# Row normalisation moved within ScalarE's step, first loads reordered, query norms applied in a later stage

**Profile.** The page is one execution under the profiler, slowest core; times in us unless marked ns, Lnnn a source line. Parts: engine busy times, 40 slices in busy tenths (PEclk is TensorE's granted clock), DMA queues, the critical chain, the costliest instruction groups (busy, mean ns, idle before and its releaser), DMA issues. The chain is left out here.

```text
span 1290.3 us, 29452 instructions
## 1 busy us (share of the span) xinstructions
PE 1127.5 (87%) x9711; PEld 900.8 (70%) x9711; DVE 950.6 (74%) x2168; ACT 725.8 (56%) x1662; POOL 707.1 (55%) x708
## 2 busy tenths in 40 slices
PE   5888888888949998988989898864999998999993
PEld 4656656656637776766767676653999997998993
DVE  6777777777847987888788887763567675777763
ACT  3444444444538775656656565523666665666662
POOL 3877777777847676766767766540023131132133
PEclk9999999999969998989999998975999998999997
DMA  3212112111141111111111112313023232233200
GB/s 112 77 63 64 61 61 64 61 62 59 33 56 31 35 42 42 41 43 36 42 44 41 41 40 52 111 39 106 33 80 104 57 106 83 57 95 98 65 15 15
DMA packets 70672, 76.41 MB, mean 59 GB/s; under 512 B 30079, under 2 KB 59878, under 8 KB 70477
## 3 DMA queue, kind: packets, MB, share of 16 engines
q1 hardware_dynamic: 42904, 55.55, 14.6%
q0 software_dynamic: 26688, 18.67, 6.2%
q10 hardware_dynamic: 1008, 1.29, 0.4%
HBM read 42.22 MB, written 35.80 MB: 60 GB/s over the span
## 5 line engine op out<-in xcount | busy, mean ns | idle before, releaser
L865 ACT ACTIVATE sq<-p_sel 128x500 f32<-128x500 f32 (+1 forms) x425 | 227.2, 577 | 97.4 <-PE p_sel L944 94.6
L1338 POOL DMA_INDIRECT out<-res,token x64 | 98.7, 1542 | 312.1 <-DVE res L1511 297.5
L332 POOL TENSOR_TENSOR feat<-qk_ext 125x544 f32<-125x544 f32 x150 | 178.8, 1222 | 34.3 <-ACT qk_ext L368 34.3
L944 PE MATMUL p_sel<-q_hlT,sel 128*128 128x250 f32 x800 | 179.4, 328 | 13.0 <-ACT sq L865 12.9
L944 PEld LDWEIGHTS p_sel<-q_hlT,sel 128*128 128x128 f32 x800 | 125.4, 196 | 54.3 <-ACT sq L865 33.4
L1456 DVE TENSOR_TENSOR h_lo<-h,h_hi 128x492 fp32r<-128x492 f32 x128 | 85.0, 668 | 103.6 <-ACT h_hi L1364 99.0
L1435 PE MATMUL p_o<-w_hi,h_hi 128*123 128x256 f32 x512 | 146.6, 286 | 5.0 <-DVE h_lo L1456 4.9
L1435 PE MATMUL p_o<-w_hi,h_lo 128*123 128x256 f32 x512 | 144.3, 282 | 0.0
L1435 PE MATMUL p_o<-w_lo,h_hi 128*123 128x256 f32 x512 | 144.2, 282 | 0.0
L500 PE MATMUL p_acc<-feat,v 125*32 125x512 f32 x800 | 105.1, 597 | 30.9 <-POOL kv L339 30.9
L1360 ACT ACTIVATE h<-p_h,b_now 128x492 f32<-128x492 f32 x128 | 85.2, 666 | 77.2 <-PE p_h L1412 67.9
(11 more groups left out here) (215 smaller groups left out, 2953.0 us busy)
## 6 DMA issues: line engine op xcount, KB each, us to landing
q_all<-in_w SPq DMA_DIRECT2D x16, 1024.0 KB, 9.6
slots<-blank SPq DMA_DIRECT2D x24, 334.4 KB
slot_rows<-slots SPq DMA_DIRECT2D x16, 501.6 KB
table<-t_st SPq DMA_DIRECT2D x50, 127.0 KB
x_all<-in_x SPq DMA_DIRECT2D x50, 125.0 KB
out<-row SPq DMA_DIRECT2D x25, 250.0 KB
out<-res,token POOLq DMA_INDIRECT x64, 5.2
q_all<-in_b SPq DMA_DIRECT2D x1, 984.0 KB
```

Source lines behind the costliest of these rows:

```text
L332: pool.tensor_tensor(products(u, h, h + 1), held_k(u, h, h + 1), shifted_k(u, h, h + 1), ALU.mult).then_inc(s_kkp, 1)
L865: act.activation(o, p_sel[k % 3][:, 0:n], ACT.Square).then_inc(s_sqd, 1)
L944: mm = pe.matmul(bank[:, c * NP:(c + 1) * NP], sel[:, (head % 2) * CH + ch, :], q_hlT[:, p, head // 2, :], start=True, stop=True)
L1338: pool.indirect_dma_start(out, bass.IndirectOffsetOnAxis(ap=token[:, (2 * p + b - 2) % 4, i:i + 1], axis=0), res[:, b, i, :], None, bounds ...
```

**Timings so far.**

| what | value |
|---|---|
| median of three runs | 1290.72 us (1289.62 to 1294.18) |
| profiled execution, its own time | 1292.32 us |
| its span in the profile | 1290.3 us |
| TensorE busy | 1127.5 us, 87% of the span |
| VectorE busy | 950.6 us, 74% |
| ScalarE busy | 725.8 us, 56% |
| GpSimd busy | 707.1 us, 55% |
| mean granted TensorE clock | 0.951 of full speed |

**Reference program.**

```python
xn = _layernorm(x)                                   # x: (6250, 256)
# graph part: xt = xn @ weight, attention scalars per node, rows gathered by edge
qkv = xn @ Wqkv.T + bqkv                             # 8 heads of 32
qn = _normalize(q) * (scale * temperature)           # per row and head
kn = _normalize(k) * scale
kv_mod = einsum('bhni,bhnj,bhne->bhije', kn, kn, vN) # sums over all rows
kv     = einsum('bhnd,bhne->bhde', kn, vN)
y = A * einsum('bhni,bhnj,bhije->bhne', qn, qn, kv_mod) + scale**2 * Bc * (qn @ kv) + scale**4 * Cc * vsum
x = x + graph part + (y[..., 1:] / y[..., :1]) @ Wproj.T + bproj
x = x + ffn(_layernorm(x))                           # 8 experts, one per row, with a capacity
```

**Patch.** ScalarE normalises tile t+2 behind the wrap copy of the keys, where it normalised tile t+3 near the end of its step. Queries are copied raw from PSUM into `q_all`, and GpSimd's product of queries and reciprocal norms goes; VectorE writes the reciprocal norms of all tiles to a kept tile `rq`, and the attention stage multiplies by them where it copied. The squares of keys and queries become two instructions. In the head the loads, the splitting of the weights and the turning of the indices stand in another order, some loads on another queue. Cut to its core:

```diff
@@ node stage, loads (SyncE)
+                sp.wait_ge(s_x[0], 16)
+                sp.dma_start(x_all[:, 2, :], x_v[:, 2, :]).then_inc(s_x[0], 16)
                 sp.dma_start(w_raw[:, :, 0:D], wqkv[:, :, 0:D]).then_inc(s_wqv, 16)
                 sp.dma_start(w_raw[:, :, D:2 * D], wqkv[:, :, 2 * D:3 * D]).then_inc(s_wqv, 16)
...
@@ GpSimd (loads of the biases and the indices are issued here now)
-                    pool.wait_ge(s_qc, t + 1)
-                    pool.tensor_tensor(q_all[:, t, :].rearrange("p (h d) -> p h d", h=H), qk_ext[:, u, 0:H, 0:HD],
-                                       rnorm[:, u, 0:H].unsqueeze(2).to_broadcast([PT, H, HD]),
-                                       ALU.mult).then_inc(s_qn, 1)
...
@@ ScalarE, step t
                         act.activation(qk_ext[:, u, :, HD:KX], qk_ext[:, u, :, 0:ND],
                                        ACT.Copy).then_inc(s_wrap, 1)
+                    if inside(t + 2, TILES):
+                        act.wait_ge(s_nmr, t + 3)
+                        wait(act, s_tp, t + 1)
+                        act.activation(xn[:, u, :], x_all[:, t + 2, :], ACT.Identity, bias=nmr[:, u:u + 1],
+                                       scale=rstd[:, u:u + 1]).then_inc(s_xn, 1)
+                    if inside(t, TILES):
                         act.wait_ge(s_qvmm, t + 1)
-                        act.activation(qk_ext[:, u, 0:H, 0:HD], p_qv[0:PT, 0:D].rearrange("p (h d) -> p h d", d=HD),
-                                       ACT.Copy).then_inc(s_qc, 1)
+                        act.activation(q_all[:, t, :], p_qv[0:PT, 0:D], ACT.Copy).then_inc(s_qc, 1)
...
-                        act.activation(qk_sq[:, u, :].rearrange("p (h d) -> p h d", d=HD), qk_ext[:, u, :, 0:HD],
+                        act.activation(qk_sq[:, u, D:2 * D].rearrange("p (h d) -> p h d", d=HD), qk_ext[:, u, :, 0:HD],
                                        ACT.Square).then_inc(s_sq, 1)
+                        act.activation(qk_sq[:, u, 0:D], q_all[:, t, :], ACT.Square).then_inc(s_sq, 1)
...
                         act.activation(norm[:, u, :], ssm[:, u, :], ACT.Sqrt).then_inc(s_norm, 1)
-                    if inside(t + 3, TILES):
-                        act.wait_ge(s_nmr, t + 4)
-                        wait(act, s_tp, t + 2)
-                        act.activation(xn[:, 1 - u, :], x_all[:, t + 3, :], ACT.Identity, bias=nmr[:, 1 - u:2 - u],
-                                       scale=rstd[:, 1 - u:2 - u]).then_inc(s_xn, 1)
...
@@ VectorE, step t
-                        dve.reciprocal(rnorm[:, u, :], norm[:, u, :]).then_inc(s_rn, 1)
+                        dve.reciprocal(rnorm[:, u, :], norm[:, u, H:2 * H]).then_inc(s_rn, 1)
+                        dve.reciprocal(rq[:, t, :], norm[:, u, 0:H]).then_inc(s_qn, 1)
...
@@ attention stage, VectorE
-                        dve.tensor_copy(q_st[:, p, :], q_all[:, bass.ds(j * 2 + 4, 2), :].rearrange("p t d -> p (t d)")
-                                        ).then_inc(s_qst, 1)
+                        dve.tensor_tensor(q_st[:, p, :].rearrange("p (t h d) -> p t h d", t=2, h=H),
+                                          q_all[:, bass.ds(j * 2 + 4, 2), :].rearrange("p t (h d) -> p t h d", h=H),
+                                          rq[:, bass.ds(j * 2 + 4, 2), :].unsqueeze(3).to_broadcast([PT, 2, H, HD]),
+                                          ALU.mult).then_inc(s_qst, 1)
```

More of the change, by code:

```diff
@@ L159, in build @@
             sums = keep("sums", [128, 2 * 66 + 2 * 18])
+            rq = keep("rq", [PT, TILES, H])
             build_a(nc, sem, ExitStack(), x_v, src, dst, wg, attn_l, attn_r, wqkvT, bqkv, temp, consts, table_v,
-                    alr_v, slots, x_all, q_full, idx_all, cst, ident, coef, coef5, lin, gram, sums)
+                    alr_v, slots, x_all, q_full, idx_all, cst, ident, coef, coef5, lin, gram, sums, rq)
             build_b(nc, sem, ExitStack(), wprojT, bproj, gate_w, gate_b, table, alr_table, out_v, slots, x_all,
-                    q_full, pair_sel, idx_all, cst, ident, coef, coef5, lin, gram, sums,
+                    q_full, pair_sel, idx_all, cst, ident, coef, coef5, lin, gram, sums, rq,
                     lambda sp: load_first(sp, q_full, first, w1, b1, w2, b2))
@@ L168, in build_a @@
 def build_a(nc, sem, scope, x_v, src, dst, wg, attn_l, attn_r, wqkvT, bqkv, temp, consts, table_v, alr_v,
-            slots, x_all, q_full, idx_all, cst, ident, coef, coef5, lin, gram, sums):
+            slots, x_all, q_full, idx_all, cst, ident, coef, coef5, lin, gram, sums, rq):
     with scope:
@@ L201, in build_a @@
         xT_lo = sb("xT_lo", [128, 2, 2, PT], F32R)
-        ext_full = sb("qk_ext", [128, 2, 2 * H, KX])
+        ext_full = sb("qk_ext", [128, 2, H, KX])
         sq_full = sb("qk_sq", [128, 2, 2 * D])
         qk_ext, qk_sq = ext_full[0:PT], sq_full[0:PT]
-        attn = ext_full[:, 0, :, :].rearrange("p h d -> p (h d)")[:, 0:2 * D].rearrange("p (a n) -> p a n", a=2)
+        attn = ext_full[:].rearrange("p s h d -> p (s h d)")[:, 0:2 * D].rearrange("p (a n) -> p a n", a=2)
         attn_w = sq_full[:, 0, :].rearrange("p (a n) -> p a n", a=2)
@@ L209, in build_a @@
         norm = sb("norm", [PT, 2, 2 * H])
-        rnorm = sb("rnorm", [PT, 2, 2 * H])
+        rnorm = sb("rnorm", [PT, 2, H])
         rsq = sb("rsq", [PT, 2, H])
@@ L229, in build_a @@
         p_sum = ps("p_sum")
-        s_cst, s_w, s_wk, s_wqv, s_bias = sem("s_cst"), sem("s_w"), sem("s_wk"), sem("s_wqv"), sem("s_bias")
+        s_cst, s_w, s_wk, s_wqv, s_bias, s_temp = sem("s_cst"), sem("s_w"), sem("s_wk"), sem("s_wqv"), sem("s_bias"), sem("s_temp")
         s_init, s_zero = sem("s_init"), sem("s_zero")
@@ L256, in held_k @@
         def held_k(u, h0, h1):
-            return view(qk_ext[:, u, H + h0, 0:1], 0, [[KX, h1 - h0], [0, ND + 1], [1, HD]])
+            return view(qk_ext[:, u, h0, 0:1], 0, [[KX, h1 - h0], [0, ND + 1], [1, HD]])
         def shifted_k(u, h0, h1):
-            return view(qk_ext[:, u, H + h0, 0:1], 0, [[KX, h1 - h0], [1, ND + 1], [1, HD]])
+            return view(qk_ext[:, u, h0, 0:1], 0, [[KX, h1 - h0], [1, ND + 1], [1, HD]])
         def products(u, h0, h1):
@@ L282, in _ @@
                 sp.dma_start(w_raw[:, :, W_K:W_K + D], wqkv[:, :, D:2 * D]).then_inc(s_wk, 16)
+                sp.wait_ge(s_x[0], 16)
+                sp.dma_start(x_all[:, 2, :], x_v[:, 2, :]).then_inc(s_x[0], 16)
                 sp.dma_start(w_raw[:, :, 0:D], wqkv[:, :, 0:D]).then_inc(s_wqv, 16)
                 sp.dma_start(w_raw[:, :, D:2 * D], wqkv[:, :, 2 * D:3 * D]).then_inc(s_wqv, 16)
[L285 to L290, removed]
+                for t in (3, 4, 5):
                     sp.wait_ge(s_x[t % 2], 16 * (t // 2))
@@ L295, in _ @@
                         sp.dma_start(temp_p[HD * r:HD * r + HD, 0, g:g + 1],
-                                     temp[R * g + r:R * g + r + 1].partition_broadcast(HD)).then_inc(s_bias, 16)
+                                     temp[R * g + r:R * g + r + 1].partition_broadcast(HD)).then_inc(s_temp, 16)
                 sp.wait_ge(s_init, 2)
@@ L323, in _ @@
                 pool.memset(kv[:, :, :, 0:1], 1.0).then_inc(s_init, 1)
-                pool.wait_ge(s_bias, 16 * H)
+                for at, c0 in ((2 * D, D), (0, 0), (D, 2 * D)):
+                    pool.dma_start(b_raw[:, at:at + D], bqkv[c0:c0 + D].partition_broadcast(128)).then_inc(s_bias, 16)
+                for n, a in enumerate((src, dst)):
+                    pool.dma_start(idx_raw[:, n, :], a.rearrange("(t p) -> t p", p=PT)).then_inc(s_ild, 16)
+                pool.wait_ge(s_temp, 16 * H)
                 pool.tensor_tensor(temp_p[:, 1, :], temp_p[:, 0, :], temp_p[:, 0, :], ALU.mult).then_inc(s_bp, 1)
@@ L338, in step @@
                     pool.wait_ge(s_rn, t + 1)
-                    pool.tensor_tensor(kv[:, u, :, 1 + HD:1 + 2 * HD], qk_ext[:, u, H:2 * H, 0:HD],
-                                       rnorm[:, u, H:2 * H].unsqueeze(2).to_broadcast([PT, H, HD]),
+                    pool.tensor_tensor(kv[:, u, :, 1 + HD:1 + 2 * HD], qk_ext[:, u, :, 0:HD],
+                                       rnorm[:, u, :].unsqueeze(2).to_broadcast([PT, H, HD]),
                                        ALU.mult).then_inc(s_kn, 1)
-                    pool.wait_ge(s_qc, t + 1)
-                    pool.tensor_tensor(q_all[:, t, :].rearrange("p (h d) -> p h d", h=H), qk_ext[:, u, 0:H, 0:HD],
-                                       rnorm[:, u, 0:H].unsqueeze(2).to_broadcast([PT, H, HD]),
-                                       ALU.mult).then_inc(s_qn, 1)
                 run(pool, 0, TILES, step)
-                pool.wait_ge(s_qn, TILES)
+                pool.wait_ge(s_kn, TILES)
             @block.scalar
@@ L353, in _ @@
                     act.dma_start(attn[:, n, :], a.partition_broadcast(128)).then_inc(s_w, 16)
-                act.dma_start(b_raw[:, 0:D], bqkv[0:D].partition_broadcast(128)).then_inc(s_wqv, 16)
```

(82 more changed lines are left out.)

**Predicted.** The prediction took a ring of waits to bound the node stage's tile, and TensorE at 6.0 us per tile afterwards. Sum: 1290.7 - 33 (loop) - 2 (head) + 2 (attention), about 1258 us, 8 in 10 between 1247 and 1272.

**Outcome.** The kernel now needs 4.5% less time.

| | before | after |
|---|---|---|
| median | 1292.45 us (4 runs, 1289.62 to 1294.2) | 1233.79 us (4 runs, 1232.4 to 1235.93) |
| ratio, 95% interval | | 0.955 (0.9523 to 0.9576) |
| span of the profiled execution | 1290.3 us | 1230.9 us |
| TensorE, VectorE, ScalarE, GpSimd busy | 87, 74, 56, 55% | 90, 79, 60, 55% |

What follows compares the result with a forecast made beforehand.

Steps and rivals of the forecast that it cites:

- one ring: Node stage: VectorE, ScalarE and TensorE wait on one another, 1.03, 1.22 and 0.62 us per tile; moving xn out frees VectorE's 1.03 us.
- GpSimd's dropped product of queries: Node stage: GpSimd loses one multiply per tile, so kn is no longer late; TensorE's wait for it was 0.62 us per tile.
- The size of that gain: Node stage: a tile falls from about 6.9 to 6.2 us, 0.65 to 0.7 us on 50 tiles, 33 us.
- TensorE's busy share of 86.87%: Node stage: TensorE, busy 86.87 us in 100, needs 6.0 us per tile and bounds the tile after the change.
- small leftovers: Node stage: the wait for t_st and the loop's turn remain, so a tile is taken at 6.2 us over TensorE's 6.0 us.
- The two engines: Node stage after the change: TensorE bounds the tile at 6.0 us, with VectorE at 5.4 us per tile.
- The head: Head: the second projection no longer stands behind a late xn; of 3.7 us of TensorE idling perhaps 2 come back.
- The attention stage: Attention stage: a 432 ns copy becomes a product like the 691 ns row; 6.5 us at most, 1 to 2 us shows.
- The other side: Node stage: ring closes elsewhere, tile stays 6.9 us; attention stage pays 6.5 us in full: 1297 us; chance of slower 0.04.

**Why the prediction was right in direction and too small.**

**The main cause.** The prediction said that VectorE, ScalarE and TensorE stood in one ring: VectorE makes a tile's nmr (the offset that the row normalisation adds) at the end of its step, ScalarE then normalises and only afterwards copies xT_hi (the transposed normalised rows), and VectorE waits for that. This is the cause of the gain. Moving the normalisation alone, with everything else as before, took the loop over the tiles from 334.4 to 285.5 us and the kernel to 1242.16 us (ratio to before 0.9612, interval 0.9591 to 0.9634). Putting it back into the changed kernel brought the loop back to 332.4 us and VectorE's wait for xT_hi back to 29.8 us in 200 us. The whole change has 281.5 us. GpSimd's dropped product of queries, which the prediction counted as a help, is worth nothing per tile: in the middle of the loop a tile takes 6.90 us before and 6.89 us with the product dropped but the normalisation in its old place; with the normalisation moved it takes 5.77 us with the product and 5.76 us without.

**The size of that gain is the step that failed.** The prediction took 6.9 us per tile down to 6.2 us, 33 us in all. The 6.9 us were right for the middle of the loop (6.90 us), but the tile fell to 5.76 us, and the loop as a whole lost 52.9 us. The new floor was read 0.44 us per tile too high, in two terms. TensorE's busy share of 86.87% was read as 6.0 us of work per tile; with the ring gone the same matmuls run in 5.76 us, with TensorE marked busy for 99.97 us in 100 and without a wait. And the 0.2 us added for "small leftovers" did not show. Of the 26 us by which the whole gain was missed, the loop makes 20; the attention stage adds 7 and the experts 5, neither of them foreseen, the head takes 5 back and the transition 1.

The busy time of before holds the tail of the last record ahead of each wait, which costs nothing when the next matmul follows. A row of key projections of the kernel after shows such tails (timeline: start, duration in us):

```profile
181.31 0.28 PE L438 MATMUL p_k<-w_lo,xT_hi 128*125 128x260 f32 x1
181.43 0.28 PE L438 MATMUL p_k<-w_hi,xT_lo 128*125 128x260 f32 x1
181.55 0.28 PE L438 MATMUL p_k<-w_hi,xT_hi 128*125 128x260 f32 x1
```

Each record is 0.28 us long, but they start 0.12 us apart. The Trainium skill, page Perfetto Trace Analysis, section Identifying the Most-Contended Engine, says that matmul busy share is no good measure of how near TensorE is to its limit, because matmuls are pipelined; this case agrees, 86.87% of a tile of 6.90 us being 5.99 us for work that fits into 5.76 us. A tile of before has two waits of TensorE, for kn and for the copy `t_st`; two tails of 0.16 us, an estimate from the records above, are enough for the 0.23 us. No run shows this by itself.

The two engines were named rightly as the next limits, but VectorE has no slack either. Without the bias matmuls on TensorE the loop stayed at 281.1 us; with VectorE making one head's products instead of four in its longest instruction it stayed at 281.4 us. Both need about 5.75 to 5.8 us per tile.

**The head** was forecast to give 2 us back, because a projection no longer stands behind a late normalisation; it cost 2.8 us up to the first accumulation. In the changed kernel VectorE takes the statistics of the third tile of x before it makes the attention weights, and stands for that load (timeline of the kernel after, idle time before in brackets):

```profile
12.12 0.43 DVE L572 BATCH_NORM_STATS2 stats<-x_all 125x6 f32<-125x256 f32 x1 [3.38 <-DMA x_all<-in_x]
```

Before, that block began at 9.17 us. The first key projection came at 18.1 in place of 15.9 us, and TensorE, idle for 2.97 us just before, was granted a mean clock of 0.76 between 20 and 30 us. Moving this block alone ahead again brought the first accumulation from 29.1 to 26.0 us, so its place is the cause of the 2.8 us (how much of that is the clock was not separated). But the last accumulation came only 0.9 us earlier, as ScalarE then stood 2.87 us for a store of `t_st` in one early step, and the total, 1232.23 us, can't be told from the 1233.79 us of the whole change.

**The attention stage** was to lose 1 to 2 us to a longer instruction. The price of the instruction was right (436 to 704 ns, 25 times), but the stage became 5.3 us shorter. What shortened it stays open. In the traces the length goes with the granted clock of TensorE in this stage: 480.4 us at 0.95 before and 475.1 us at 0.97 after; 483.9 us at 0.94 in the kernel with the normalisation alone moved, and 475.6 to 477.7 us at 0.96 to 0.97 in the others. The clock is large enough for the whole difference where TensorE bounds the stage: 0.05 of 482 us is 24 us of lost clock before, 0.03 of 477 us is 14 us after, an estimate from the two rows of the stage. Whether the clock fell because TensorE stood more, or for another reason, no run shows. With the plain copy back there and the norms applied by GpSimd in the node stage, the one trace shows 475.7 us, but four of the five executions took 5 to 7 us longer than that one, at a lower clock. So the product is neither shown to shorten the stage nor ruled out, and the kept tile of norms, the loads on GpSimd's queue and the longer VectorE program were not tried alone.

**The experts**, which the diff does not touch, became 5.1 us shorter, and nothing in the prediction covers that. The trace of before shows VectorE at the loop's one turn back there (timeline):

```profile
1086.95 1.25 DVE L1456 TENSOR_TENSOR h_lo<-h,h_hi 128x492 fp32r<-128x492 f32 x2 [4.09 <-issue]
```

It waits 4.09 us for nothing that the profile shows. TensorE waits with it, and its granted clock is 0.50 from 1087 to 1092 us:

```profile
1087.85 0.57 PE L1435 MATMUL p_o<-w_hi,h_hi 128*123 128x256 f32 x1 [4.51 <-DVE h_lo L1456]
```

After the change no such wait is there. The queue of instruction loads tells the two apart in this stage, first before, then after (packets, MB, share):

```profile
q14 instruction: 17, 0.14, 0.1%
```

```profile
q14 instruction: 11, 0.09, 0.1%
```

The kernel with the normalisation alone moved has VectorE's old program, and shows a wait of 4.04 us at the same place and 17 packets; none of the six traced kernels with the longer VectorE program has such a wait (two of them, with the normalisation put back and with the copy put back, have 11 and 12 packets). The Trainium skill, page Runtime: NRT & Kernel Launch, section Instruction fetch mechanics, says that a taken branch whose target is no longer held makes the engine fetch it before it can go on. The 4.09 us at the turn of a loop fit that reading; that the program's length or place in memory decides it was not tested by itself.

**The other side** named in the prediction, that the ring closes elsewhere because xn stands ahead of the query and value copies, did not come: ScalarE then waits for the queries' projection for 3.9 us in 200 us, and TensorE for nothing.

**What to carry to other kernels.**

When one engine stands for another at a fixed place in every turn, follow the ring of in-order steps that closes there. An operation that can be done a step later or earlier, out of the ring, is worth about the whole wait on every turn, as far as the next limit allows; here a wait of 1.03 us went and the turn fell by 1.14 of 6.90 us. Read the length of a turn from the middle of the loop (the mean from the first start to the last, 6.79 us, holds shorter turns at both ends), and the floor of TensorE from the distance of matmul starts in an unbroken run, not from its busy share. When two kernels differ by a few us in a stage that the change hardly touches, compare the granted clock of that stage before looking for a cause in the code. After such a gain, relieve each candidate for the next limit by an experiment before working on one: here two engines are full together, and work taken from either alone brings nothing.

**What the runs showed of the hardware that was not expected.**

A stage whose code was not changed ran 5.1 us faster, with six packets fewer on an instruction queue and a 4.09 us wait of VectorE gone at the turn of a loop. In the kernel after, TensorE was granted its full clock through the whole loop at 99.97 to 100 us busy in 100, as it was at 86.87 us before. Stretches at the lower of its two levels, 0.50 of full speed or 1.2 GHz, follow stretches in which it had stood idle: 20 to 24 us in the kernel after, behind 2.97 us of idling, and 1087 to 1092 us in the kernel before, behind 4.51 us. The mean granted clock of the attention stage differed between kernels, 0.94 to 0.97, and between executions of one kernel the mean over the span went from 0.946 to 0.957 (the plain copy put back, 1239.81 and 1232.78 us).
